# Sparse attention after a routed FFN: row statistics three batches ahead, GpSimd's step in another order, the value eviction behind the next rows' normalisation

## The chip, the cores and the metric

The kernel runs on one core of a Trainium2 chip. Its engines are TensorE (PE, with its weight loads shown apart as PEld), VectorE (DVE), ScalarE (ACT), GpSimd (POOL) and SyncE (SP, which here only issues DMAs). Each engine works through its own queue in program order and waits on semaphores. The metric is the device time of one execution in microseconds; smaller is better. 0.5% of it, 2.6 us, is about what a measurement can tell from no change.

## What is computed

The input x is 16 batches of 256 rows of 128 numbers, float32. Four blocks follow each other, each as x = x + block(layernorm(x)): linear attention, a routed FFN (8 experts, one per row), sparse attention, and the same FFN again. The change touches the third block and one line that both FFNs use:

```
def _L0_attn_b_ref(x, w_qkv, b_qkv, w_o, b_o, w_iq, b_iq, w_ik, b_ik, w_iw, b_iw):
    qkv = x @ w_qkv.T + b_qkv
    Q, K, V = jnp.split(qkv, 3, axis=-1)
    Q, K = (_rope(Q), _rope(K))
    iq = (x @ w_iq.T + b_iq).reshape(B, S, IDX_HEADS, IDX_DIM)
    ik = x @ w_ik.T + b_ik
    iw = x @ w_iw.T + b_iw
    head_scores = jax.nn.relu(jnp.einsum('bqhd,bkd->bhqk', iq, ik))
    index_scores = jnp.einsum('bhqk,bqh->bqk', head_scores, iw)
    _, top_idx = jax.lax.top_k(index_scores, k)            # k = 32 of 256 keys
    ...                                                     # keys outside the 32 get -inf
    logits = jnp.einsum('bqd,bkd->bqk', Q, K) * scale + attn_bias
    attn = jax.nn.softmax(logits, axis=-1)
    return jnp.einsum('bqk,bkd->bqd', attn, V) @ w_o.T + b_o
```

The FFN sends each row to the expert with the largest of 8 logits, computes relu(x W1 + b1) W2 + b2 there and multiplies by the gate.

## The kernel before

The rows are 32 tiles of 128 (two tiles, C = 2, are one batch), all kept in X. Every engine has its own program, written out by hand; the order of the code is the order of its queue. The kernel has five parts: linear attention (to about 75 us), routing, the first expert phase (to 193 us), sparse attention (195 to about 412 us), routing and the second expert phase (to the end).

**Expert phases.** 39 incidences of a tile and an expert run as a pipeline (L605, L819, L1156). VectorE handles incidence j - 2 at base j: it takes half of the hidden evictions (L1179), multiplies mask and gate (gm, L1171), adds the bias (yb, L1185) and adds the result to the row (L1191), which releases the tile's store: of SP to x2 in the first phase (L360), of GpSimd to out in the second (L433). The tile numbers are in registers, loaded from the table ti (L297, called by loaded) where opens (L306) says so: at base 2, at base 32 and at every eighth base. On VectorE the bases run to 40, and the last group of values, loaded at base 32, already reaches to the last incidence.

**Sparse attention** is a software pipeline over 16 batches. A step s works on several batches at once:

- GpSimd (L477 on) gathers rows of a batch from x2 in their old order (gather_x, L441, two DMAs), forms the inverse deviations rs2 (inverse_std, L451: a small addition, then a power), multiplies the projections by cosine (L481) and sine (L483), adds two pairs of index-head scores (add_heads, L466, once per tile, each after ScalarE's weighting L934), adds the two rotated halves to qr (L488) and adds the output bias to X (L493).
- VectorE (L1270 on) finishes the index scores (L1274 with head_sum, L1280), adds the mask penalty to the logits (mask_logits, L1288), runs the top-32 search as four rounds i = 0 to 3 of MAX8 and MATCH_REPLACE (L1329, L1332), and beside these rounds (beside(i)) does the row work: xf_b (L1262, rows for the next router) and shifts (L1237, nb = -mean times rs2, for the next batch) after round 0; attended (L1245, L1250) and spread_x2 (L1210, statistics of the batch two ahead) after round 2; spread_x3 (L1217) and aggregate_both (L1229) after round 3.
- ScalarE (L876 on) evicts the projections (projected, L888; pair 3 is the last rotated key half and vb, the values, L891), takes the exponential (L901), evicts the turned probabilities prT (L910), evicts iw (L915), normalises the next batch's rows (xb, L864), evicts the index scores in four pieces (rel, L927), weights two of the heads (L934), turns the found keys into the penalty pen (L944).
- TensorE (L652 on) projects (L660, L663), turns the probabilities (L670), multiplies them by vb (L724), then computes index scores (L679), the logits (L734), and the router's parts.

Buffers are in pairs, so the eviction of vb for batch b waits until TensorE has multiplied with the vb of batch b - 2 (semaphore PV), which happens in the same step.

Of the kernel before, what the change touches and what calls it, by code (L numbers as in the profile page):

```python
# [10 lines left out]
ALU = mybir.AluOpType  # L11
# [3 lines left out]
P = 128  # L15
B, S, D = 16, 256, 128
# [15 lines left out]
KEEP_ROUTE, KEEP_GATHER = 32, 60  # L32
AHEAD = 8
# [86 lines left out]
def build(nc, x, w_attn, w_idx, w_experts, b1_cols, b2, w_router, cols, b_out, b_o, b_iw, b_r, consts, out):  # L120
    with ExitStack() as ctx:  # L121
# [184 lines left out]
        def opens(st, lag):  # L306

            return (st.base - HEAD) % TURN == 0 or st.base == lag or st.base == T
# [61 lines left out]
        def _(pool):  # L370
# [80 lines left out]
            def inverse_std(u):  # L451

                r = u % 2
                lo, hi = (0 if u + 2 < B else C), (2 * C if u >= 2 else C)
                pool.wait_ge(b_["mv"], u + 3)
                after(pool, b_["xb"], min(u + 1, B))
                after(pool, tails[1]["xf"], u - 3)
                pool.tensor_tensor(vpe2[r][:, lo:hi], mv2[r][:, lo:hi, 1], eps[:, lo:hi], ALU.add).then_inc(b_["ve"], 1)
                pool.wait_ge(b_["ve"], u + 3)
# [13 lines left out]
            gather_x(1)  # L473
            inverse_std(-2)
            gather_x(2)
            inverse_std(-1)
            for s in range(B + 2):  # L477
                b, r = s, s % 2
                if b < B:
                    pool.wait_ge(b_["pje"], 8 * b + 7)  # L480
# [10 lines left out]
                if b < B:  # L491
                    pool.wait_ge(b_["xb"], b + 1)
                    pool.tensor_tensor(X[:, b * C:(b + 1) * C, :], X[:, b * C:(b + 1) * C, :],  # L493
                                       bo_bc[:, :].unsqueeze(1).to_broadcast([P, C, D]), ALU.add).then_inc(b_["xo"], 1)
                if b + 3 < B:
                    gather_x(b + 3)
# [249 lines left out]
        def _(act):  # L746
# [110 lines left out]
            def normalise_b(st, lag):  # L857
# [4 lines left out]
                for c in range(C):  # L862
                    at = bass.ds(b * C + c, 1)
                    ins = act.activation(xb[r][:, c, :], X[:, at, :].rearrange("p a d -> p (a d)"), ACT.Identity,  # L864
                                         scale=rs2[r][:, c:c + 1], bias=nb[r][:, c:c + 1])
# [10 lines left out]
            for st in (Step(s) for s in range(B + 4)):  # L876
                b, r = st.item(0), st.slot(0, 2)

                def projected(pair):

                    act.wait_ge(b_["pj"], 5 * b + pair + 1)
                    for i in (2 * pair, 2 * pair + 1):
# [28 lines left out]
                if st.on(0, B):  # L911
                    projected(3)
# [41 lines left out]
        def _(dve):  # L954
# [249 lines left out]
            def spread_x2(st):  # L1204

                b, r = st.item(-2), st.slot(-2, 2)
                alone(dve, b_["x"][r], 16 * C * (st.lap(-2, 2) + 1), passed["dve"])
# [11 lines left out]
            def aggregate_both(st):  # L1219
# [3 lines left out]
                if st.on(-2, B):  # L1223
                    alone(dve, b_["st"], C * (u + 3), passed["dve"])
# [164 lines left out]
```

## Time and profile before

| | |
|---|---|
| time, median of 3 runs | 526.47 us (526.26 to 528.31) |
| the profiled execution's own time | 526.44 us, of which 524.6 us are the span of the trace |
| busy: PE, DVE, ACT, POOL | 437.1, 381.6, 336.1, 288.2 us of the span |
| sparse attention: first gather issued, last xf | 195.6 us, 409.3 us |
| one step of it, from batch 3 on | 11.82 us |

A view names instructions by engine, line and operation with the tile written and the tiles read. In a timeline each line has the start, the duration, the engine, the line of the kernel and, in brackets, how long the engine had been idle and what released it. A duration includes time in which an instruction has been issued and stands still inside its engine.

### The profile page before, as it was taken

Reading aid. Unit: us, or ns where it says so; the run is one execution under the profiler, and the core shown is the slowest. Engines: PE = TensorE matmul, PEld = TensorE weight load, DVE = VectorE, ACT = ScalarE, POOL = GpSimd, SP = SyncE. Lnnn points to the kernel's source line nnn. Section 1 sums busy time; section 2 is a strip of 40 time slices with the busy share of each in tenths; the row PEclk is TensorE's granted clock in tenths of the full one; section 3 lists DMA queues with packets and bytes.
Section 4 is the critical chain, followed back from the end, with each engine's and each line's share of the span. In section 5 each row is a group of like instructions: output and inputs, shape, how many; then the busy total and the mean of one; then the engine's idle time right before and its main releaser. Section 6 shows DMA issues by size and latency. Waiting matters only on the chain. (4 is left out here: it accounts for less than half of the span.)

```text
span 524.6 us, 11633 instructions
## 1 busy us (share of the span) xinstructions
PE 437.1 (83%) x3048; PEld 379.5 (72%) x3048; DVE 381.6 (73%) x1501; ACT 336.1 (64%) x934; POOL 288.2 (55%) x329
## 2 busy tenths in 40 slices
PE   2689994999999887888899999888966589999990
PEld 1579883988998876566677766666644589988990
DVE  5799985736666641699999999999997646666570
ACT  1468872156676633888888888888872117666750
POOL 4764441077430005888877887878650037677751
PEclk9999996799999989999999999999986599999997
DMA  8942232134331101001111111111001213222210
GB/s 243 289 155 72 71 91 62 2 91 115 103 89 33 32 30 32 10 12 31 31 31 37 48 39 32 31 32 32 20 22 40 21 32 109 73 80 81 62 42 15
DMA packets 45070, 32.42 MB, mean 62 GB/s; under 512 B 13524, under 2 KB 39508, under 8 KB 45012
## 3 DMA queue, kind: packets, MB, share of 16 engines
q1 hardware_dynamic: 39892, 19.11, 13.0%
q0 software_dynamic: 5120, 12.62, 8.9%
q8 instruction: 26, 0.43, 0.3%
q14 instruction: 32, 0.26, 0.2%
HBM read 19.10 MB, written 12.62 MB: 60 GB/s over the span
## 5 line engine op out<-in xcount | busy, mean ns | idle before, releaser
L427 POOL DMA_INDIRECT big<-rows,gidx x64 | 61.5, 961 | 56.6 <-DVE gidx L1147 28.2
L639 PE MATMUL bank<-WE,hT 128*128 x624 | 83.6, 277 | 7.4 <-ACT hT L847 6.1
L629 PE MATMUL bank<-X,w 128*128 x624 | 83.4, 277 | 1.1 <-DVE hT L1179 0.4
L639 PEld LDWEIGHTS bank<-WE,hT 128*128 128x128 f32 x624 | 75.9, 192 | 9.5 <-issue 9.4
L629 PEld LDWEIGHTS bank<-X,w 128*128 128x128 f32 x624 | 75.8, 192 | 3.1 <-issue 3.0
L660 PE MATMUL bank<-xbT,WB 128*128 128x256 f32 x224 | 59.2, 394 | 13.1 <-ACT xbT L872 8.6
L1179 DVE TENSOR_SCALAR hT<-bank,w 128x128 f32<-128x128 f32 x156 | 47.6, 347 | 22.0 <-PE bank L629 10.9
L839 ACT ACTIVATE w<-WE 128x644 f32 x78 | 57.2, 734 | 3.8 <-DVE big L1191 3.3
L447 POOL DMA_INDIRECT X<-x,pidx x32 | 31.6, 988 | 48.7 <-DMA x<-big 41.2
L660 PEld LDWEIGHTS bank<-xbT,WB 128*128 128x128 f32 x224 | 38.7, 189 | 25.1 <-ACT iq L888 10.9
L834 ACT ACTIVATE X<-bank 128x128 f32<-128x128 f32 x64 | 17.7, 277 | 59.1 <-PE bank L620 59.1
L847 ACT ACTIVATE hT<-bank,w 128x128 f32<-128x128 f32 x156 | 48.3, 364 | 9.4 <-PE bank L629 9.4
L1332 DVE MATCH_REPLACE8 wk<-m,wk 128x256 f32<-128x256 f32 x128 | 51.3, 408 | 0.0
L1329 DVE MAX8 m<-wk 128x8 f32<-128x256 f32 x128 | 47.5, 412 | 0.0
L433 POOL DMA_INDIRECT out<-big,gidx x32 | 31.3, 978 | 17.1 <-DVE big L1191 10.7
L1191 DVE SCALAR_TENSOR_TENSOR big<-yb,gm,big 128x128 f32 x78 | 27.6, 353 | 16.4 <-DVE yb L1185 14.1
L466 POOL TENSOR_TENSOR head_sum<-big 128x256 f32<-128x256 f32 x32 | 23.5, 736 | 27.7 <-ACT big L934 27.7
L679 PE MATMUL bank<-ik,iq 64*128 64x256 f32 x256 | 37.8, 402 | 0.7 <-ACT big L927 0.7
L927 ACT ACTIVATE big<-bank 128x512 f32<-128x512 f32 x64 | 34.7, 594 | 1.1 <-PE bank L679 1.0
L1185 DVE TENSOR_TENSOR yb<-bank,w 128x128 f32<-128x128 f32 x78 | 22.6, 290 | 13.0 <-PE bank L639 12.7
L514 PE MATMUL bank<-cst 128*128 128x128 f32 x188 | 28.6, 326 | 2.5 <-DVE big L1191 2.5
L514 PEld LDWEIGHTS bank<-cst 128*128 128x128 f32 x188 | 28.0, 175 | 2.7 <-DVE big L1191 2.7
(161 smaller groups left out, 1033.0 us busy)
## 6 DMA issues: line engine op xcount, KB each, us to landing
WE<-w_experts SPq DMA_DIRECT2D x2, 2048.0 KB, 11.4
rows<-xf SPq DMA_DIRECT2D x32, 128.0 KB, 2.1
rows<-X SPq DMA_DIRECT2D x32, 128.0 KB, 2.6
X<-x SPq DMA_DIRECT2D x4, 512.0 KB, 6.7
x<-big SPq DMA_DIRECT2D x32, 64.0 KB, 1.5
big<-rows,gidx POOLq DMA_INDIRECT x64, 2.8
WB<-w_idx SPq DMA_DIRECT2D x1, 640.0 KB, 5.8
WE<-b SPq DMA_DIRECT2D x1, 512.0 KB, 12.7
```

The lines of the kernel that those rows point to most:

```text
L427: pool.indirect_dma_start(xg[:, j, :], None, rows_dram[n], bass.IndirectOffsetOnAxis(ap=gidx[:, j:j + 1], axis=0)).then_inc(f["g"][j % G_R ...
L514: pe.transpose(where, ident, ident)
L629: mm = pe.matmul(bank[r + 2 * (k // 2)][:, k % 2 * P:(k % 2 + 1) * P], w1[st.slot(1, 4)][:, k * P:(k + 1) * P], moving, start=True, stop=True)
L639: mm = pe.matmul(bank[4 + r][:, 0:D], hT[r][:, k, :], WE[:, bass.ds(expert[(s - 2) % TURN], 1), W2_AT + k * D:W2_AT + (k + 1) * D].rearran ...
L660: mm = pe.matmul(to, WB[:, i * D:(i + 1) * D], xbT[r][:, :], start=True, stop=True)
L679: mm = pe.matmul(bank[h % 2][:, h // 2 * S:(h // 2 + 1) * S], iq[r][lo:lo + IDX_DIM, h // 2, c * P:(c + 1) * P], ik[r][lo:lo + IDX_DIM, :] ...
L839: act.activation(w1[st.slot(0, 4)][:, :], WE[:, bass.ds(expert[st.base], 1), 0:W1_LEN].rearrange("p a w -> p (a w)"), ACT.Copy).then_inc(f ...
L847: act.activation(hT[r][:, k, :], bank[r][:, k * P:(k + 1) * P], ACT.Relu, bias=w1[st.slot(1, 4)][:, B1_AT + k:B1_AT + k + 1]).then_inc(f[" ...
L927: act.activation(rel[r][:, c, i::2, :], bank[i][:, :].rearrange("p (h k) -> p h k", h=2), ACT.Relu).then_inc(b_["rel"], 1)
L1179: dve.tensor_scalar(hT[r][:, k, :], bank[2 + r][:, k % 2 * P:(k % 2 + 1) * P], w1[st.slot(1, 4)][:, B1_AT + k:B1_AT + k + 1], 0.0, ALU.add ...
L1329: dve.max(m8[:, c, :], wk[r][:, c, :]).then_inc(b_["v"], 1)
L1332: dve.match_replace(wk[r][:, c, :], m8[:, c, :], wk[r][:, c, :], NEG).then_inc(b_["v"], 1)
```

## The change

There are four edits.

1. **Rows are prepared one batch sooner.** A constant LEAD = 3 takes the place of 2: gather_x, the statistics (spread_x2, aggregate_both) and inverse_std of a batch run one step earlier; VectorE's nb is formed two batches ahead instead of one, and shifts and xf_b stand after round 1 instead of round 0. Before the loop three batches are prepared instead of two.
2. **GpSimd's step has another order**: power, gathers, bias on X, cosine, sine, rotation sum, both head sums. Before: cosine, sine, head sum, rotation sum, head sum, power, bias, gathers.
3. **ScalarE evicts vb after iw and xb** instead of before them.
4. **opens** gets the condition st.base <= T, so the load of tile numbers at VectorE's base 40 falls away in both expert phases.

```
+LEAD = 3
...
         def opens(st, lag):
-            return (st.base - HEAD) % TURN == 0 or st.base == lag or st.base == T
+            return st.base <= T and ((st.base - HEAD) % TURN == 0 or st.base == lag or st.base == T)
...
             gather_x(0)
             gather_x(1)
+            inverse_std(-3)
+            gather_x(2)
             inverse_std(-2)
-            gather_x(2)
-            inverse_std(-1)
+            gather_x(3)
             for s in range(B + 2):
                 b, r = s, s % 2
+                inverse_std(s - 1)
+                if b + LEAD + 1 < B:
+                    gather_x(b + LEAD + 1)
                 if b < B:
+                    pool.wait_ge(b_["xb"], b + 1)
+                    pool.tensor_tensor(X[:, b * C:(b + 1) * C, :], X[:, b * C:(b + 1) * C, :],
+                                       bo_bc[:, :].unsqueeze(1).to_broadcast([P, C, D]), ALU.add).then_inc(b_["xo"], 1)
                     pool.wait_ge(b_["pje"], 8 * b + 7)
...
-                    add_heads(b, r, 0)
                     pool.wait_ge(b_["rp"], 2 * (b + 1))
                     after(pool, b_["S"], C * (b - 1))
                     pool.tensor_tensor(qr[r][:, :, :], qk[r][:, 0:2, :], qk[r][:, 2:4, :], ALU.add).then_inc(b_["qr"], 1)
+                    add_heads(b, r, 0)
                     add_heads(b, r, 1)
-                inverse_std(s)
...
-                if b + 3 < B:
-                    gather_x(b + 3)
+            inverse_std(B + 1)
...
                 if st.on(0, B):
-                    projected(3)
+                    projected(3, (0,))
                     act.wait_ge(b_["pj"], 5 * (b + 1))
...
                 if st.on(-1, B):
                     normalise_b(st, -1)
+                if st.on(0, B):
+                    projected(3, (1,))
...
-            for u in (-2, -1):
+            for u in range(-LEAD, 0):
                 spread_x2(Step(u))
                 aggregate_both(Step(u))
-            shifts(Step(0), 0)
+                if u + 1 < 0:
+                    shifts(Step(u + LEAD), 0)
...
-                    if i == 0 and st.on(3, B):
+                    if i == 1 and st.on(3, B):
                         xf_b(st)
-                    if i == 0 and st.on(-1, B):
-                        shifts(st, -1)
+                    if i == 1 and st.on(-2, B):
+                        shifts(st, -2)
                     if i == 2 and st.on(2, B):
                         attended(st)
-                    if i == 2 and st.on(-2, B):
+                    if i == 2 and st.on(-LEAD, B):
                         spread_x2(st)
```

GpSimd's queue from its first gathers of sparse attention to the first head sums, before (L447 gathers, L460 power, L481 cosine, L483 sine, L466 head sums, L488 rotation sum, L493 bias on X):

```order
L447 DMA X<-x,pidx 128x128 x4
L458 TENSOR_TENSOR vpe_0<-mv_0,eps 128x2
L460 TENSOR_TENSOR rs_0<-vpe_0,mhalf 128x2
L447 DMA X<-x,pidx 128x128 x2
L458 TENSOR_TENSOR vpe_1<-mv_1,eps 128x2
L460 TENSOR_TENSOR rs_1<-vpe_1,mhalf 128x2
L481 TENSOR_TENSOR big<-big,cst 128x512
L483 TENSOR_TENSOR big<-big,cst 128x512
L466 TENSOR_TENSOR head_sum<-big 128x256
L488 TENSOR_TENSOR qr<-big 128x512
L466 TENSOR_TENSOR head_sum<-big 128x256
```

The same place in the changed kernel, from the power of the second batch on (L448 gathers, L486 bias, L489 and L491 cosine and sine, L495 rotation sum, L467 head sums):

```order
L459 TENSOR_TENSOR vpe_0<-mv_0,eps 128x2
L461 TENSOR_TENSOR rs_0<-vpe_0,mhalf 128x2
L448 DMA X<-x,pidx 128x128 x2
L459 TENSOR_TENSOR vpe_1<-mv_1,eps 128x2
L461 TENSOR_TENSOR rs_1<-vpe_1,mhalf 128x2
L448 DMA X<-x,pidx 128x128 x2
L486 TENSOR_TENSOR X<-X,bo_bc 128x256
L489 TENSOR_TENSOR big<-big,cst 128x512
L491 TENSOR_TENSOR big<-big,cst 128x512
L495 TENSOR_TENSOR qr<-big 128x512
L467 TENSOR_TENSOR head_sum<-big 128x256 x2
```

Behind the second batch's power stood the first cosine; now two gathers, a power and the bias stand between them, and the rotation sum stands ahead of both head sums.

ScalarE's queue in a middle step, before, from the turned probabilities to the first index scores:

```order
L910 ACTIVATE prT<-bank 128x512
L888 ACTIVATE big<-bank,COL 128x256
L891 ACTIVATE vb<-bank 128x256
L915 ACTIVATE iw<-bank 128x8
L864 ACTIVATE xb<-X,nb,rs_1 128x128 x2
L927 ACTIVATE big<-bank 128x2x256 x2
```

And now:

```order
L912 ACTIVATE prT<-bank 128x512
L890 ACTIVATE big<-bank,COL 128x256
L917 ACTIVATE iw<-bank 128x8
L866 ACTIVATE xb<-X,nb,rs_0 128x128 x2
L893 ACTIVATE vb<-bank 128x256
L931 ACTIVATE big<-bank 128x2x256 x2
```

The eviction of vb moved behind three instructions and is now the last one ahead of the index scores.

VectorE's queue at the end of an expert phase, before, from the result of the last incidence but one to the end:

```order
L1191 SCALAR_TENSOR_TENSOR big<-yb1,gm1,big 128x128
L297 TENSOR_LOAD ti
L1171 ISA
L1171 TENSOR_TENSOR gm0<-big,mine 128x1
L1185 TENSOR_TENSOR yb0<-bank4,w1_2 128x128
L1191 ISA
L1191 SCALAR_TENSOR_TENSOR big<-yb0,gm0,big 128x128
```

And now:

```order
L1195 SCALAR_TENSOR_TENSOR big<-yb1,gm1,big 128x128
L1175 ISA
L1175 TENSOR_TENSOR gm0<-big,mine 128x1
L1189 TENSOR_TENSOR yb0<-bank4,w1_2 128x128
L1195 ISA
L1195 SCALAR_TENSOR_TENSOR big<-yb0,gm0,big 128x128
```

The load of tile numbers between the last two incidences is gone.

## Rows read from the trace of the kernel before

**Rows 1.** End of the second expert phase: timelines (start, us, engine, what).

```profile
510.29 2.24 PE L639 MATMUL bank<-WE,hT 128*128 x16
514.07 0.16 DVE L1171 TENSOR_TENSOR gm<-big,mine 128x1 f32<-128x1 f32 x1 [1.83 <-issue]
512.51 0.96 POOL L433 DMA_INDIRECT out<-big,gidx  x1 [0.82 <-DVE big L1191]
515.26 0.96 POOL L433 DMA_INDIRECT out<-big,gidx  x1 [1.78 <-DVE big L1191]
```

**Rows 2.** End of the first expert phase: VectorE's timeline.

```profile
191.96 0.16 DVE L1171 TENSOR_TENSOR gm<-big,mine 128x1 f32<-128x1 f32 x1 [1.82 <-issue]
```

**Rows 3.** Start of sparse attention: timelines of GpSimd, VectorE and ScalarE.

```profile
205.03 0.72 POOL L460 TENSOR_TENSOR rs<-vpe,mhalf 128x2 f32<-128x2 f32 x1
209.18 1.27 POOL L481 TENSOR_TENSOR big<-big,cst 128x512 f32<-128x512 f32 x1 [3.42 <-ACT big L888]
224.28 0.91 POOL L466 TENSOR_TENSOR head_sum<-big 128x256 f32<-128x256 f32 x1
216.74 0.75 DVE L1329 MAX8 m<-wk 128x8 f32<-128x256 f32 x2
226.79 0.53 ACT L901 ACTIVATE lg<-lg,lmin 128x256 f32<-128x256 f32 x1
```

**Rows 4.** A middle step: ScalarE's timeline.

```profile
312.94 0.39 ACT L891 ACTIVATE vb<-bank 128x256 f32<-128x256 f32 x1 [0.89 <-PE bank L724]
314.08 1.09 ACT L927 ACTIVATE big<-bank 128x512 f32<-128x512 f32 x2
318.38 0.91 ACT L944 ACTIVATE pen<-wk,far 128x256 f32<-128x256 f32 x2
324.77 0.38 ACT L891 ACTIVATE vb<-bank 128x256 f32<-128x256 f32 x1 [0.89 <-PE bank L724]
```

**Rows 5.** Index scores on TensorE and their eviction: the middle step, then batch 15.

```profile
312.84 1.13 PE L679 MATMUL bank<-ik,iq 64*128 64x256 f32 x8
383.77 1.13 PE L679 MATMUL bank<-ik,iq 64*128 64x256 f32 x8
385.01 1.08 ACT L927 ACTIVATE big<-bank 128x512 f32<-128x512 f32 x2 [0.69 <-PE bank L679]
```

**Rows 6.** A middle step: VectorE's timeline.

```profile
311.00 0.15 DVE L1237 SCALAR_TENSOR_TENSOR nb<-mv,rs 128x2 f32<-128x2 f32 x1
312.51 0.75 DVE L1329 MAX8 m<-wk 128x8 f32<-128x256 f32 x2
317.40 1.02 DVE L1274 SCALAR_TENSOR_TENSOR wk<-big,iw,head_sum 128x256 f32<-128x256 f32 x1
318.92 0.42 DVE L1288 CUSTOM_DVE_ANT_0 lg<-bank,pen 128x256 f32<-128x256 f32 x1 [0.50 <-ACT pen L944]
```

**Rows 7.** A middle step: GpSimd's timeline.

```profile
308.89 0.82 POOL L493 TENSOR_TENSOR X<-X,bo_bc 128x256 f32<-128x256 f32 x1
309.88 1.04 POOL L447 DMA_INDIRECT X<-x,pidx  x1 [0.17 <-issue]
312.20 1.27 POOL L481 TENSOR_TENSOR big<-big,cst 128x512 f32<-128x512 f32 x1
313.43 1.27 POOL L483 TENSOR_TENSOR big<-big,cst 128x512 f32<-128x512 f32 x1
316.19 0.72 POOL L466 TENSOR_TENSOR head_sum<-big 128x256 f32<-128x256 f32 x1 [1.49 <-ACT big L934]
316.87 1.26 POOL L488 TENSOR_TENSOR qr<-big 128x512 f32<-128x512 f32 x1
```

**Rows 8.** VectorE beside back-to-back GpSimd work, near the kernel's start.

```profile
11.28 4.73 DVE L1004 TENSOR_SCALAR v<-mv 128x8 f32<-128x8 f32 x1
14.75 1.12 POOL L388 IOTA tile_tab<- 128x1024 bf16 x1
```

**Rows 9.** The step that starts the last search: VectorE's timeline.

```profile
391.28 0.89 DVE L1280 SCALAR_TENSOR_TENSOR wk<-big,iw,wk 128x256 f32<-128x256 f32 x1
```

More of the change, by code:

```diff
@@ L453, in inverse_std @@
                 r = u % 2
-                lo, hi = (0 if u + 2 < B else C), (2 * C if u >= 2 else C)
-                pool.wait_ge(b_["mv"], u + 3)
-                after(pool, b_["xb"], min(u + 1, B))
+                lo, hi = (0 if u + LEAD < B else C), (2 * C if u >= 2 else C)
+                pool.wait_ge(b_["mv"], u + LEAD + 1)
+                after(pool, b_["xb"], min(u + LEAD - 1, B))
                 after(pool, tails[1]["xf"], u - 3)
                 pool.tensor_tensor(vpe2[r][:, lo:hi], mv2[r][:, lo:hi, 1], eps[:, lo:hi], ALU.add).then_inc(b_["ve"], 1)
-                pool.wait_ge(b_["ve"], u + 3)
+                pool.wait_ge(b_["ve"], u + LEAD + 1)
                 pool.tensor_tensor(rs2[r][:, lo:hi], vpe2[r][:, lo:hi], mhalf[:, 0, lo:hi], ALU.pow).then_inc(b_["rs"], 1)
@@ L864, in normalise_b @@
                     ins = act.activation(xb[r][:, c, :], X[:, at, :].rearrange("p a d -> p (a d)"), ACT.Identity,
-                                         scale=rs2[r][:, c:c + 1], bias=nb[r][:, c:c + 1])
+                                         scale=rs2[(b - LEAD) % 2][:, c:c + 1], bias=nb[r][:, c:c + 1])
                 ins.then_inc(b_["xb"], 1)
@@ L877, in _, with projected @@
                 b, r = st.item(0), st.slot(0, 2)
-                def projected(pair):
+                def projected(pair, which=(0, 1)):
                     act.wait_ge(b_["pj"], 5 * b + pair + 1)
-                    for i in (2 * pair, 2 * pair + 1):
+                    for i in (2 * pair + w for w in which):
                         src = bank[2 + pair % 2][:, i % 2 * S:(i % 2 + 1) * S]
@@ L1204, in spread_x2 @@
             def spread_x2(st):
-                b, r = st.item(-2), st.slot(-2, 2)
-                alone(dve, b_["x"][r], 16 * C * (st.lap(-2, 2) + 1), passed["dve"])
-                alone(dve, b_["mv"], b, passed["dve"])
+                b, r = st.item(-LEAD), st.slot(-LEAD, 2)
+                dve.wait_ge(b_["x"][r], 16 * C * (b // 2 + 1))
+                after(dve, b_["mv"], b)
                 for c in range(C):
@@ L1222, in aggregate_both @@
                 after(dve, tails[1]["xf"], u - 3)
-                if st.on(-2, B):
-                    alone(dve, b_["st"], C * (u + 3), passed["dve"])
+                if st.on(-LEAD, B):
+                    dve.wait_ge(b_["st"], C * (u + LEAD + 1))
                 if st.on(2, B):
@@ L1258, in xf_b @@
                 after(dve, tails[1]["store"][r], 32 * st.lap(3, 2))
-                dve.wait_ge(b_["rs"], b + 5)
+                dve.wait_ge(b_["rs"], b + LEAD + 3)
                 u = (st.base - 1) % 2
@@ L1317, in beside @@
                         spread_x3(st)
-                    if i == 3 and (st.on(2, B) or st.on(-2, B)):
+                    if i == 3 and (st.on(2, B) or st.on(-LEAD, B)):
                         aggregate_both(st)
```

9 lines of the change are left out of this document (3 added, 6 removed).

## The prediction

> **What bounds the kernel now.** I read the times by part first, then the timelines of each engine in the parts that the change touches. No engine is full over the span, so what counts is in each part the chain that closes a step. In the expert phases it is short at the change: VectorE stands idle for 1.8 us ahead of the last incidence, in both phases [rows 1, 2]. In sparse attention a middle step takes 324.77 - 312.94 = 11.83 us [rows 4], and that step repeats some 14 times. The reader is to see a loop through two engines. TensorE's index scores start at 312.84 and ScalarE starts to evict them at 314.08 [rows 4, 5]; from there ScalarE runs without a gap through weighting, xbT, the penalty (318.38) and the first exponential; then TensorE runs without a gap from turning the probabilities to the next index scores. VectorE waits 0.50 us for the penalty and its instruction before that takes 1.02 us [rows 6]: the same add starts 317.40 while GpSimd's rotation sum runs until 316.87 + 1.26 = 318.13, and ends 0.29 after it [rows 7]. So VectorE has about 1.0 us to spare in a step. GpSimd idles 1.49 us ahead of a head sum [rows 7].
>
> **Part by part.**
>
> *The load of tile numbers at base 40.* It is an instruction fewer on VectorE, twice. In the second phase TensorE's last product is done at 510.29 + 2.24 = 512.53, and the gate product, ready to run long before, starts at 514.07 [rows 1]. Without the load VectorE waits for TensorE only, so its result comes 1.5 us sooner. GpSimd would then be asked at 513.7; its DMA before started at 512.51 and two of its DMA starts are some 1.3 apart (309.88 and two of them end the pair at 312.20 [rows 7] gives 1.2), so the last one starts at 513.8 instead of 515.26: -1.5. Behind it nothing changes. In the first phase the same idle time of 1.82 stands [rows 2], the last store waits for it, and all gathers wait for the stores: -1.6. Sum -3.0, and I find nothing that could take it back: the values are in registers from base 32.
>
> *Preparing three batches before the loop.* This is paid by GpSimd in front. Its queue after the second batch's power, done at 205.03 + 0.72 = 205.75, held the first cosine, which began at 209.18 after 3.42 of waiting for ScalarE [rows 3]. Now stand there: two gathers of 2.3 each (309.88 to 312.20) plus 0.15 of issue, the third power with its addition 1.0, and the bias on X at 309.88 - 308.89 = 0.99 [rows 7]. That sums to 6.8, so the first cosine starts at 212.55, 3.4 late. Cosine and sine at 1.24, rotation sum 1.25, two head sums 0.7 each give the second head sum's end at 217.8. VectorE's search then starts at 219.2 instead of 216.74 [rows 3]. GpSimd's next turn is full too: power 1.0, gathers 2.45, bias 1.0, 3.7 for the rotation, 1.4 for the head sums, together 9.6, so the second batch's head sums are ready at 227.4 where they were at 224.28 + 0.91 = 225.19 [rows 3]. VectorE needs them for its add, two mask passes lie behind that, and the second exponential, at 226.79 now [rows 3], comes at 229.1 to 229.7. From there ScalarE and TensorE, the loop above, are late by 2.3 to 2.9; I take 2.5. One turn later GpSimd has its power, gathers and bias done by about 232, when ScalarE's projections, late by 2.5 themselves, come in, so the loss is paid once. Bounds: 1.3, if the late penalty alone counts (ScalarE's place in its own queue hides the rest), and 3.5, if the first head sum's 3.4 goes through whole.
>
> *The new order on GpSimd, middle steps.* The sequence around the step boundary is nearly the old one: head sum, power, gathers, bias, cosine. Cosine still starts at 312.20. The rotation sum moves into the idle 1.49 us: 314.70 to 315.96, ahead of the head sum at 316.19 [rows 7]. TensorE asked for it a step later anyway. VectorE's add at 317.40 is then not held up and would be over by about 317.9, but its next instruction waits for the penalty at 318.92 all the same [rows 6]: nothing gained. Gathers and statistics come a step earlier; who waited for them had no idle time here, so nothing either.
>
> *nb and xf behind round 1.* nb moves from 311.00 by one round, the 1.44 us to the next MAX8 at 312.51 with nb's own time, to 312.44. There GpSimd's cosine runs, 312.20 to 313.47 [rows 6, 7]. nb has two inputs in SBUF like the add at 317.40, which stood still for just such a GpSimd instruction, so I expect it to stand until 313.5: 1.0 us, and VectorE has 1.0 us to spare. That is tight, and ScalarE idles 0.89 us a step besides [rows 4]. I take 0; bounds 0 and 0.3 a step, 0 to +4 in all.
>
 GPSIMD Engine Reference, section "Instruction dispatch", of the Trainium skill adds that GpSimd's cores go on to the next instruction without waiting for each other unless a semaphore stands between. By that the port might not come free between cosine and sine, and nb would stand until 314.7; this is the second rival below.
>
> *vb behind iw and xb.* vb waits 0.89 us for TensorE's product with the old values [rows 4]; iw and xb, some 0.9 together, fit into that wait. It looks like a gain of 0.9 a step. But what follows is the eviction of the index scores, and TensorE has them only then: with batch 15 there is no xb, ScalarE idles 0.69 us, and still starts 385.01 - 383.77 = 1.24 after TensorE began, just as 314.08 - 312.84 = 1.24 in a middle step [rows 4, 5]. Two chains of equal length meet there and one is shortened. I take 0; the bounds are 0 and -0.3 a step (vb's own slot), 0 to -4.
>
> *End of sparse attention.* The add at 391.28 took 0.89 [rows 9] where GpSimd's bias on X of batch 15 ran beside it. That bias now stands before batch 15's cosine. VectorE's last search is the chain there, so -0.4.
>
> **The sum.** -3.0 + 2.5 + 0 + 0 - 0.4 = -0.9. Against the profiled execution's own 526.44 that gives 525.5; the median, 526.47, is the same number for this purpose. About 0.5%, 2.6 us, is what a measurement here can tell from no change.
>
> **The rivals.**
>
> *First rival: the start is cheaper or a step gets shorter.* If VectorE and ScalarE absorb half of GpSimd's lateness at the start (1.3 in place of 2.5) and the vb edit gives 0.1 a step (1.4), the time is 526.4 - 3.0 + 1.3 - 0.4 - 1.4 = 522.9. For it: the lengths 1.24 and 1.24 are equal to 0.02 only. Against: batch 15 shows the floor without xb. Chance 0.17.
>
> *Second rival: cosine and sine hold VectorE as one block.* For it: near the start VectorE's instruction of 11.28 stood 4.73 us, to 16.01, through the boundary of two GpSimd instructions at 14.75 and beyond [rows 8]. Then nb stands until 313.43 + 1.27 = 314.70, 2.2 us, 1.2 more than VectorE has to spare. The mask comes 1.1 late, which ScalarE, with idle time behind the exponentials, passes on in part; the penalty is late by 0.1. That is 0.1 to 0.4 a step, and the same at the start once, 1. I take 0.15 x 14 + 1 = 3: 528.5. Chance 0.22.
>
> *Third rival, slower: the rotation sum holds VectorE as well.* The block then ends at 315.96 instead of 314.70. It decides from the point where nb is held for more than about 2.2 us, because then the last round of the search ends after ScalarE's turn for the penalty at 318.38 and ScalarE, the loop itself, waits. Price: 3.45 - 2.2 = 1.25 a step, 17 in all: 542. Against: the rotation sum waits for the sine's own completion, a gap in which VectorE can enter. Chance 0.05.
>
> *Fourth: it doesn't do what it says.* If the load at base 40 was not what VectorE stood for, the 3.0 stay: 528.5. Against: the idle time has no releaser but "issue", twice alike [rows 1, 2]. Chance 0.04.
>
> **How the numbers follow.** The forecast has 0.52, the rivals 0.17, 0.22, 0.05 and 0.04. The predicted time is 525.5. The forecast with its own bounds reaches from 524.3 to 527.5; the first rival goes down to 522.9, the second and fourth lie at 528.5 and up to 530. Range 522.8 to 530. Faster by over 0.5% means below 523.8: the first rival, 0.17. Slower by over 0.5% means above 529.1: the third rival and a third of the second and fourth, 0.14. Within: 0.69.
>
> **What would show it.** The gate product of the last incidence at 0.2 us behind the instruction before it, in both phases. The step's length 11.8 in the middle; 12.0 or more speaks for the second rival, 13 for the third, 11.7 or less for the first. nb's duration near 1 us (2.2 in the second rival). ScalarE's idle time gone from vb and standing ahead of the index scores' eviction, 1.22 to 1.25 behind TensorE's start. The first cosine 6.8 us behind the end of the second batch's power (3.4 before), and the second exponential 33.7 behind the first gather's issue (31.2 before). Wrong at the root would be a middle step that changes by more than 0.3.

## The result, and the profile after

The changed kernel takes 544.79 us (median of 10; 539.41 to 546.59), the kernel before on the same chip 528.52 us (526.17 to 530.15, 10 runs). The ratio is 1.031, 95% interval 1.027 to 1.034: slower by 16.3 us, outside the range and on the side to which I had given 0.14. The profiled execution of the changed kernel is one of its longer ones (548.45 us; span 546.6), and further down the executions of e1 (eight from 526.8 to 530.9, two near 542) and of e3 (three near 533.5, two near 542.5) fall in two groups, of which the ratios take the first, while e3's profile shows the second.

All of the loss lies in sparse attention. From the first gather of X to the first instruction of the second route 204.2 us pass before (195.61 to 399.82) and 228.9 after (194.04 to 422.93). I use this part length below, because what lies ahead of it differs by over 3 us from one profile to the next: with the loads gone, the first gather is issued at 193.93 us in e6 and at 197.28 in e13. ScalarE's evictions of vb, at 312.94 and 324.77 before [rows 4], give the step: in the middle it is 14.17 us instead of 11.83. They stand in the timeline of ScalarE after (columns in this and the next timelines: start us, busy us, engine, line, operation, out<-in, and in brackets the idle time before and what ended it):

```profile
311.99 0.88 ACT L866 ACTIVATE xb<-X,nb,rs 128x128 f32<-128x128 f32 x2
312.97 0.38 ACT L893 ACTIVATE vb<-bank 128x256 f32<-128x256 f32 x1
314.05 1.08 ACT L931 ACTIVATE big<-bank 128x512 f32<-128x512 f32 x2 [0.70 <-PE bank L681]
...
320.69 0.91 ACT L948 ACTIVATE pen<-wk,far 128x256 f32<-128x256 f32 x2 [0.49 <-DVE wk L1338]
...
327.14 0.38 ACT L893 ACTIVATE vb<-bank 128x256 f32<-128x256 f32 x1
```

The idle time has left vb and stands ahead of the index scores' eviction, as forecast; new is that ScalarE's penalty waits for VectorE's search. Timeline of VectorE in the same step:

```profile
312.84 3.62 DVE L1267 TENSOR_SCALAR xf<-X,mv,rs 128x128 f32<-128x128 f32 x2
316.38 0.69 DVE L1242 SCALAR_TENSOR_TENSOR nb<-mv,rs 128x2 f32<-128x2 f32 x1
```

and of GpSimd:

```profile
307.87 0.35 POOL L459 TENSOR_TENSOR vpe<-mv,eps 128x4 f32<-128x4 f32 x1 [1.03 <-DVE mv L1233]
308.30 1.03 POOL L461 TENSOR_TENSOR rs<-vpe,mhalf 128x4 f32<-128x4 f32 x1
309.53 1.04 POOL L448 DMA_INDIRECT X<-x,pidx  x1 [0.19 <-issue]
310.87 0.95 POOL L448 DMA_INDIRECT X<-x,pidx  x1 [0.30 <-issue]
311.84 0.75 POOL L486 TENSOR_TENSOR X<-X,bo_bc 128x256 f32<-128x256 f32 x1
312.53 1.28 POOL L489 TENSOR_TENSOR big<-big,cst 128x512 f32<-128x512 f32 x1
313.76 1.27 POOL L491 TENSOR_TENSOR big<-big,cst 128x512 f32<-128x512 f32 x1
315.11 1.26 POOL L495 TENSOR_TENSOR qr<-big 128x512 f32<-128x512 f32 x1
316.33 0.72 POOL L467 TENSOR_TENSOR head_sum<-big 128x256 f32<-128x256 f32 x1
```

The reader is to lay the three over each other. xf is asked 0.31 us behind the cosine's start; its first half takes 2.29 us, to 315.13, when the sine is over. The second takes 1.41, to 316.45, which is the end of the rotation sum. nb is asked just behind the start of the head sum and ends with it, at 317.07. Together 4.31 us for three instructions that take 0.74 when GpSimd doesn't compute. All xf instructions of the kernel, by one line of the profile (durations ns min/median/max), before and after:

```profile
L1262 DVE TENSOR_SCALAR xf<-X,mv,rs x32: 249/341/455, 239.6 to 409.5; 128x128 f32<-128x128 f32 x32
```

```profile
L1267 DVE TENSOR_SCALAR xf<-X,mv,rs x32: 249/1409/2746, 242.1 to 432.6; 128x128 f32<-128x128 f32 x32
```

So much for the stall; why it comes back in each step is in the first GpSimd row: the power's addition now waits 1.03 us for VectorE's mv. Power, gathers, bias and cosine follow at a fixed distance behind VectorE's statistics, and VectorE's xf follows them at a fixed distance too (mv 307.41, xf 312.84; cosine 312.53). A stall of VectorE makes GpSimd late by as much, so they meet at the same place in the next step. Busy time of each engine by stretch (columns PE, PEld, DVE, ACT, POOL busy us (instructions), granted TensorE clock, DMA share, GB/s), before and then after:

```profile
234.00:360.00 126.00, 113.30 (x678) 86.88 (x676) 118.50 (x491) 111.69 (x309) 100.38 (x109) 1.00 0.13 34
```

```profile
240.00:366.00 126.00, 99.26 (x570) 72.77 (x569) 124.52 (x409) 96.34 (x254) 82.36 (x90) 0.97 0.10 29
359.00:368.00 9.00, 8.35 (x28) 5.95 (x28) 8.83 (x37) 5.59 (x15) 3.38 (x5) 0.62 0.11 31
```

VectorE does 409 instructions in 124.5 busy us instead of 491 in 118.5: it is the bound now, with stalls that read as work. TensorE idles more, and in one step its granted clock is 0.62 over 9 us, between the levels of 1.2 and 2.4 GHz. That step, from vb at 355.47 to vb at 371.50, is 16.0 us long.

The step lengths account for the growth of the part in this profile. Sum of the 15 steps 197.97 us against 174.87: the first three +1.0, eight of 13.3 to 14.2 us +17.9, the slow-clock step +4.2, the last three 0. With +1.5 ahead of the first vb (first gather to vb 14.94 instead of 13.39) that is 24.6 of the 24.7 by which the part grew. The median execution is 3.7 us shorter than the profiled one, and no profile shows where.

### The profile page after: what moved, and what is told of

The parts are those of the page before. It is cut to its first block and busy times, and to the rows that moved or that the text cites. A ratio compares the mean times of both kernels' runs of the same rounds, so it can differ in the third digit from the quotient of the medians.

```text
span 546.6 us, 11648 instructions
## 1 busy us (share of the span) xinstructions
PE 445.3 (81%) x3048; PEld 382.3 (70%) x3048; DVE 410.7 (75%) x1501; ACT 340.2 (62%) x934; POOL 288.4 (53%) x331
## 5 line engine op out<-in xcount | busy, mean ns | idle before, releaser
L662 PE MATMUL bank<-xbT,WB 128*128 128x256 f32 x224 | 63.6, 420 | 11.1 <-ACT iq L890 7.2
L662 PEld LDWEIGHTS bank<-xbT,WB 128*128 128x128 f32 x224 | 42.7, 206 | 23.1 <-ACT iq L890 12.4
L448 POOL DMA_INDIRECT X<-x,pidx x32 | 31.6, 987 | 47.7 <-DMA x<-big 39.8
L467 POOL TENSOR_TENSOR head_sum<-big 128x256 f32<-128x256 f32 x32 | 23.4, 731 | 39.2 <-ACT big L938 39.1
L1267 DVE TENSOR_SCALAR xf<-X,mv,rs 128x128 f32<-128x128 f32 x32 | 41.2, 1326 | 0.0
L1195 DVE SCALAR_TENSOR_TENSOR big<-yb,gm,big 128x128 f32 x78 | 27.5, 353 | 16.0 <-DVE yb L1189 14.2
L938 ACT ACTIVATE big<-big,iw 128x256 f32<-128x256 f32 x64 | 29.1, 508 | 0.6
```

What stands on the lines that cost most here:

```text
L662: mm = pe.matmul(to, WB[:, i * D:(i + 1) * D], xbT[r][:, :], start=True, stop=True)
L1267: ins = dve.tensor_scalar(xf[r][:, c, :], one_tile(b, c), mv2[u][:, C + c, 0:1], rs2[u][:, C + c:C + c + 1], ALU.subtract, ALU.mult)
```

## The experiments

Each was timed against the kernel before on the same chip. "Part" is the length from the first gather to the second route in its profile (204.2 before, 228.9 after); "hold" is xf and nb together in a middle step, beyond the 0.74 us that they need.

**e1, xf alone back.**

```diff
-                    if i == 1 and st.on(3, B):
+                    if i == 0 and st.on(3, B):
                         xf_b(st)
                     if i == 1 and st.on(-2, B):
                         shifts(st, -2)
```

> Only the two normalisations of xf go back behind the first round of the search; nb stays behind the second, and everything else is as changed. Theory P (VectorE's small instructions are each held by a GpSimd instruction on the shared port; the two xf instructions cost 3.6 us a step there and 0.6 in the old place): xf is back at 0.3 each beside power and gathers, nb alone meets the cosine and stands 1.0 us, or 2.2 if it also loses to the sine. The step is 11.8 to 12.4 us, the time 525 to 533, that is 12 to 20 below the changed kernel. Rival Q (the step grew because GpSimd's own order or the earlier gathers delay the chain, whatever VectorE does): stays within 3 us of the changed kernel's 545.

530.73 us, ratio 1.002 (0.998 to 1.006). Steps are 11.82, hold 0.84, part 210.6. In the middle nb stands 0.48, to the cosine's end at 306.84, and GpSimd doesn't wait for mv:

```profile
303.92 1.09 DVE L1267 TENSOR_SCALAR xf<-X,mv,rs 128x128 f32<-128x128 f32 x2
...
306.38 0.48 DVE L1242 SCALAR_TENSOR_TENSOR nb<-mv,rs 128x2 f32<-128x2 f32 x1
```

The two xf instructions, moved by one round, carry 14 of the 16 us. Theory P stands, rival Q falls. One step in the profile is 16.0 us long here too, at a clock of 0.70 to 0.77; without it the part would be 4 shorter. Just ahead of that step xf's second half stands 3.19 us, and GpSimd waits 2.38 for mv, this once.

**e2, nb alone back** (the opposite line of the same edit).

> The opposite half: nb goes back behind the first round, xf stays behind the second. Theory P: xf's two instructions still stand 3.6 us, nb's 0.69 is gone, so a step is 13.5 instead of 14.2 us and the time about 0.7 x 13 = 9 us below the changed kernel, 534 to 538. A rival by which nb alone is the trouble (it is the one with two inputs in SBUF, the one that the prediction counted): 525 to 530.

538.09 us, ratio 1.021 (1.016 to 1.025), part 217.2. Steps 13.54, hold 2.94: xf 3.11 and nb 0.57, so xf's two instructions still stand, and GpSimd waits 0.40 for mv. The time is just above the expected 534 to 538.

**e3, both back.**

```diff
-                    if i == 1 and st.on(3, B):
+                    if i == 0 and st.on(3, B):
                         xf_b(st)
-                    if i == 1 and st.on(-2, B):
+                    if i == 0 and st.on(-2, B):
                         shifts(st, -2)
```

> Both go back behind the first round; three batches ahead, the loads, GpSimd's new order and ScalarE's vb stay. Theory P: the rest of the change is worth what the prediction said, -0.9, so 0.994 to 1.001 of the kernel before (525 to 529). Rival Q: 540 or more.

533.63 us, ratio 1.011 (1.006 to 1.016). A miss for my 525 to 529. Its profile is of the execution that took 542.63 us. VectorE:

```profile
309.51 3.75 DVE L1267 TENSOR_SCALAR xf<-X,mv,rs 128x128 f32<-128x128 f32 x2
313.19 0.15 DVE L1242 SCALAR_TENSOR_TENSOR nb<-mv,rs 128x2 f32<-128x2 f32 x1
```

and GpSimd:

```profile
308.98 0.96 POOL L448 DMA_INDIRECT X<-x,pidx  x1 [0.30 <-issue]
309.97 0.76 POOL L486 TENSOR_TENSOR X<-X,bo_bc 128x256 f32<-128x256 f32 x1
310.69 1.26 POOL L489 TENSOR_TENSOR big<-big,cst 128x512 f32<-128x512 f32 x1
311.92 1.26 POOL L491 TENSOR_TENSOR big<-big,cst 128x512 f32<-128x512 f32 x1
313.26 1.27 POOL L495 TENSOR_TENSOR qr<-big 128x512 f32<-128x512 f32 x1
```

xf's second half (3.20 us) is asked 0.1 us into the bias and stands through bias, cosine and sine, until the gap of 0.08 us ahead of the rotation sum, which waits for the sine's result. GpSimd again waits for mv (1.92), steps are 13.77. So it isn't the place behind the second round that is bad as such: xf is caught behind the first round too when it falls into GpSimd's row of four, and in this profile the wait for mv keeps it there. No profile was kept of an execution near 533.5, so what its 5 us above the kernel before consist of isn't shown; that xf can stand through all three is shown by e1 as well (the 3.19 us above).

**e4, the loads alone**, on the kernel before.

```diff
-            return (st.base - HEAD) % TURN == 0 or st.base == lag or st.base == T
+            return st.base <= T and ((st.base - HEAD) % TURN == 0 or st.base == lag or st.base == T)
```

> The kernel before with the last loads of tile numbers gone, nothing else. The prediction's term: -3.0 us. Rival (TensorE's clock): since the clock-keeping transposes no longer fall right, the first two steps' projections run at 0.83 of the clock, 1.4 us longer each, and half of the gain in the first phase comes back: -1.5 to -2.0. Rival (the load isn't what VectorE stood for): 0.

526.32 us, ratio 0.997 (0.994 to 1.000): 1.7 less, where the clock rival had 1.5 to 2.0. The interval still holds my 3.0 and nearly reaches 0, so the time alone doesn't choose. TensorE at the start of sparse attention; before first:

```profile
192.93 8.28 PE L514 MATMUL bank<-cst 128*128 128x128 f32 x60 [2.50 <-DVE big L1191]
203.61 0.44 PE L691 MATMUL bank<-cst,xb 128*128 128x128 f32 x2 [2.40 <-ACT xb L864]
204.52 3.62 PE L660 MATMUL bank<-xbT,WB 128*128 128x256 f32 x14 [0.47 <-ACT xbT L872]
```

```profile
192.38 6.77 PE L514 MATMUL bank<-cst 128*128 128x128 f32 x60 [0.94 <-DVE big L1191]
203.13 0.44 PE L691 MATMUL bank<-cst,xb 128*128 128x128 f32 x2 [3.98 <-ACT xb L864]
204.04 5.09 PE L660 MATMUL bank<-xbT,WB 128*128 128x256 f32 x14 [0.47 <-ACT xbT L872]
```

With 0.94 us of idle time ahead of them instead of 2.50, the 60 transposes take 6.77 us instead of 8.28 and are over earlier; TensorE then idles 3.98 us and the first projections take 5.09. The part is 206.0 long, 1.8 more than before: between these two profiles the first phase's gain is gone by the first step. A caution belongs to it. Ahead of sparse attention e5, e9, e14 and e15 have the same code as the kernel before, loads included, and their first projections take 5.14, 4.98, 3.62 and 5.17 us. So the low clock at this place also comes with the loads in place, and how much of their gain it takes in a median execution isn't shown.

**e8 and e13, loads with more clock-keeping transposes.** e8 has 80, e13 has 92:

```diff
-KEEP_ROUTE, KEEP_GATHER = 32, 60
+KEEP_ROUTE, KEEP_GATHER = 32, 92
```

> The kernel before with the last loads of tile numbers gone and 80 clock-keeping transposes ahead of sparse attention in place of 60. Without the loads the 60 run at full clock from 192.38 to 199.15, TensorE idles 3.98 us ahead of the first xb and the granted clock falls to 0.86 in the first step's projections, 5.09 us in place of 3.62. Theory C (that is why only 1.7 of 3.0 us came out): the 20 more end at about 201.4, ahead of the first xb, the projections are back at 3.6 and the time is 3.0 us below the kernel before. Rival (the 1.3 is lost elsewhere): as the loads alone, 1.7 below.

> The kernel before without the last loads of tile numbers, and 92 clock-keeping transposes in place of 60. At 0.112 us each they close TensorE's idle time of 1.76 us ahead of the first xb to about 0.4. Theory C (the clock falls in that idle time): the first projections take 3.6 us instead of 5.1, the part from the first gather to the route is 204.2 us long as in the kernel before instead of 205.9, and the time is 3.0 below the kernel before, ratio 0.9943, and 1.5 below the loads alone. Rival: the projections get faster and the part stays 205.9 long, or they stay slow.

e8: 525.75 us, ratio 0.992 (0.990 to 0.995); but TensorE idles 1.76 us, the projections still take 5.11 and the part is 205.8, so its profile contradicts what I expected of it. e13: 525.77, ratio 0.995 (0.993 to 0.997), and its profile is what theory C had asked for:

```profile
194.60 10.26 PE L514 MATMUL bank<-cst 128*128 128x128 f32 x92 [0.94 <-DVE big L1191]
205.31 0.44 PE L691 MATMUL bank<-cst,xb 128*128 128x128 f32 x2 [0.45 <-ACT xb L864]
206.22 3.62 PE L660 MATMUL bank<-xbT,WB 128*128 128x256 f32 x14 [0.47 <-ACT xbT L872]
```

Idle time 0.45, projections 3.62, part 204.2, granted clock 1.00 from 190 to 232 (with the loads alone it is 0.83 from 200 to 210). Between the profiles of e4 and e13, which differ only in the number of transposes, the clock makes the 1.8 us. The times of e4, e8 and e13 (526.32, 525.75, 525.77) lie too close to tell them apart.

**e5, e14 and e15, the move alone**, on the kernel before: both instructions, nb alone, xf alone. GpSimd's order, batches ahead, loads and vb stay.

```diff
-                    if i == 0 and st.on(3, B):
+                    if i == 1 and st.on(3, B):
                         xf_b(st)
-                    if i == 0 and st.on(-1, B):
+                    if i == 1 and st.on(-1, B):
                         shifts(st, -1)
```

> The kernel before with xf and nb moved behind the second round of the search, nothing else: GpSimd's order, batches ahead, loads and vb are as before. Theory P: the cosine (0.2 us ahead of xf) and the sine hold xf's two instructions for 2.3 us in place of 0.6; VectorE had about 1.0 us to spare in a step, so steps are 12.4 to 13 us and the time 535 to 545. In the old order GpSimd gets its power after ScalarE's last head sum. Rival L (the loop VectorE's statistics -> power -> gathers -> bias -> cosine -> xf needs the new order to close): steps of 11.8 to 12.0, 528 to 531.

> The kernel before with nb alone moved behind the second round. The prediction's own case: nb is asked 0.2 us behind the cosine's start and stands 1.0 us, to the cosine's end, VectorE has that to spare, steps stay at 11.83: ratio 0.998 to 1.003. If it also loses to the sine it stands 2.3 us and steps grow by 0.5 to 1.2: 535 to 545. At the start nb also stands in front of the third batch's xb, which costs up to 5 once.

> The kernel before with xf alone moved behind the second round. Its second instruction stands until the cosine's end, 1.65 us for both in place of 0.59, and nothing behind it stands: VectorE's step is longer by 1.06, about what it has to spare: 0 to 0.3 a step, 528.5 to 533. If xf carries the whole loss of the move: 545 or more.

e5: 552.53 us, ratio 1.043 (1.037 to 1.049), worse than the whole change and above my 535 to 545. e14: 540.78, ratio 1.026 (1.022 to 1.031), far above the 0.998 to 1.003 of the prediction's own case. e15: 535.91, ratio 1.015 (1.009 to 1.020). The sum of the two alone, 4.1%, is what both together cost. e5's profile in a middle step, VectorE, then GpSimd, then ScalarE:

```profile
302.05 1.65 DVE L1262 TENSOR_SCALAR xf<-X,mv,rs 128x128 f32<-128x128 f32 x2
303.62 1.23 DVE L1237 SCALAR_TENSOR_TENSOR nb<-mv,rs 128x2 f32<-128x2 f32 x1
```

```profile
302.34 1.27 POOL L481 TENSOR_TENSOR big<-big,cst 128x512 f32<-128x512 f32 x1
303.56 1.27 POOL L483 TENSOR_TENSOR big<-big,cst 128x512 f32<-128x512 f32 x1
```

```profile
304.89 0.88 ACT L864 ACTIVATE xb<-X,nb,rs 128x128 f32<-128x128 f32 x2 [1.37 <-DVE nb L1237]
```

Steps are 13.17. They are long for another reason than in the changed kernel. Here GpSimd never waits for mv in the middle steps; but nb is made for the very next batch, and ScalarE's xb, which stands ahead of the eviction of the index scores, waits 1.37 us for it. So a late nb delays ScalarE at once. With nb made two batches ahead, as in the changed kernel, no xb waits for it. In e14 nb stands 1.06, the 1.0 that I had forecast, and the middle steps are 11.97: nb alone costs 0.15 a step there. Its 12 us come from elsewhere. At the start nb, asked beside the end of the second gather, stands 2.80 until the sine is over, and the third batch's xb waits 3.41 for it: the second step is 18.0 us long instead of 12.0 (17.2 in e5). Two later steps are 13.4, nb 2.28 and xb's wait 1.6 in each. The changed kernel makes nb a batch earlier and is spared this (11.45 there). In e15 xf stands 2.18 and GpSimd waits for mv (0.41), so the loop through mv closes in the old order as well; steps are 12.50. My expectation, 0 to 0.3 a step, was too low. Rival L, by which the loop needs the new order, falls with e15 and not with e5.

**e6 and e12, a wait between cosine and sine**, in the changed kernel and in e5.

```diff
                                        ALU.mult).then_inc(b_["rp"], 1)
+                    pool.wait_ge(b_["rp"], 2 * b + 1)
                     pool.tensor_tensor(qk[r][:, 2:4, :], qk[r][:, 2:4, :], const("sin")...
```

> The changed kernel with one wait more: GpSimd's sine waits until its own cosine is complete, as its rotation sum already waits for both. If VectorE can only get in where GpSimd has such a gap (consecutive GpSimd instructions form a block), the first xf instruction now ends with the cosine, the second with the sine, nb with the rotation sum: the stall falls from 4.3 to about 3.5 us and the time to 535 to 540. If VectorE loses to one GpSimd instruction per instruction whatever the gap, or loses all alike: as the changed kernel, 541 to 546.

> The kernel before with xf and nb behind the second round, and GpSimd's sine waiting for its own cosine. Without that wait VectorE's second xf instruction ends at the cosine's end, nb is asked just behind the sine's start and stands 1.23; steps are 13.17 and the time 552.5. Theory G (VectorE gets in only at a gap between two GpSimd instructions, which a wait on GpSimd's own last result opens): nb gets into the gap of 0.07 us ahead of the sine, stands 0.15, steps are 12.0 to 12.3, time 535 to 541. If the gap doesn't matter: 550 to 555.

e6: 531.56 us, ratio 1.005 (1.002 to 1.007). A wait *added* takes 13 us off the changed kernel. VectorE, then GpSimd:

```profile
302.87 2.40 DVE L1268 TENSOR_SCALAR xf<-X,mv,rs 128x128 f32<-128x128 f32 x2
305.20 0.15 DVE L1243 SCALAR_TENSOR_TENSOR nb<-mv,rs 128x2 f32<-128x2 f32 x1
```

```profile
302.58 1.27 POOL L489 TENSOR_TENSOR big<-big,cst 128x512 f32<-128x512 f32 x1
303.92 1.27 POOL L492 TENSOR_TENSOR big<-big,cst 128x512 f32<-128x512 f32 x1
305.27 1.28 POOL L496 TENSOR_TENSOR qr<-big 128x512 f32<-128x512 f32 x1
```

The wait costs GpSimd 0.1 us and leaves a gap ahead of the sine. xf's first half now ends at the cosine's end (1.07 us instead of 2.29), the second at the sine's, and nb slips through ahead of the rotation sum. Hold 1.81 instead of 3.57, steps 12.40. I had expected 3.5 us of stall and 535 to 540; nb's getting in free made it better. e12: 543.08, ratio 1.027 (1.022 to 1.031), 9.5 less than e5; nb 0.15 instead of 1.23 and steps 12.09, both as expected. The time is above my 541, and the profile has two steps of 15.7 and 15.2 us in the middle; in both, xb first waits 1.8 for nb, and then the granted clock is low (0.50 from 292 to 297, 0.66 from 379 to 384).

**e7, the cosine behind nb**, in the changed kernel.

```diff
                     pool.wait_ge(b_["pje"], 8 * b + 7)
+                    pool.wait_ge(b_["nb"], min(b + 3, B))
+                    after(pool, tails[1]["xf"], b - 2)
```

> The changed kernel with one wait more on GpSimd: its cosine waits until xf and nb of the same step are done. Theory P with the loop (VectorE's statistics release GpSimd's power, the cosine follows at a fixed distance and meets xf again in each step): xf is back at 0.6 us, nb at 0.15, GpSimd starts its cosine about 1 us later than it could, and has that to spare; steps of 11.8 to 12.0 us, time 526 to 531. Rival Q (VectorE's stall is a symptom; GpSimd's queue is too long since the gathers and the power stand in front of the cosine): steps get longer still, 548 or more.

526.34 us, ratio 0.993 (0.991 to 0.996): faster than both kernels, the gain of the loads included. GpSimd, then VectorE:

```profile
315.13 1.28 POOL L491 TENSOR_TENSOR big<-big,cst 128x512 f32<-128x512 f32 x1 [0.58 <-DVE nb L1244]
```

```profile
309.50 0.42 DVE L1296 CUSTOM_DVE_ANT_0 lg<-bank,pen 128x256 f32<-128x256 f32 x1 [1.07 <-ACT pen L950]
...
314.33 0.59 DVE L1269 TENSOR_SCALAR xf<-X,mv,rs 128x128 f32<-128x128 f32 x2
314.84 0.15 DVE L1244 SCALAR_TENSOR_TENSOR nb<-mv,rs 128x2 f32<-128x2 f32 x1
```

GpSimd gives up 0.58 us a step and VectorE gets 3.57 back. The middle steps are 11.83, one like the other, with the clock at 1.00 from 240 to 366; VectorE waits 1.07 us for the penalty, so ScalarE and TensorE bound the step as before the change. Rival Q, by which VectorE's stall was a symptom, expected 548 or more.

**e9, vb alone**, on the kernel before: vb behind iw and xb.

> The kernel before with ScalarE's eviction of vb behind iw and xb, nothing else. The prediction's term: 0, since the eviction of the index scores starts 1.24 us behind TensorE either way; step 11.83, ratio 0.998 to 1.002. Its bound: -0.3 a step, -4 in all, 0.992.

528.61 us, ratio 1.000 (0.998 to 1.003), steps 11.83: the term of 0 holds within 0.3%.

**e10 and e11, the start.** e10 is e7 with 80 transposes; e11 is e10 with the third power, the fourth gather and the first bias behind the first batch's rotation and head sums.

> The changed kernel with GpSimd's cosine behind nb, and 80 clock-keeping transposes in place of 60. The middle steps stay 11.83. If the clock's 1.3 to 1.5 us counts here too: 1.3 below the kernel with the cosine behind nb alone, 525. If GpSimd's queue ahead of the first cosine sets the start in this kernel, faster projections end earlier and wait: no change, 526.3.

> As the one before, and at the start GpSimd takes the first batch's rotation and head sums ahead of the third power, the fourth gather and the first bias. Theory: the prediction's +2.5 at the start is this queue, so 2 to 2.5 us come back: 522.5 to 524. Rival: VectorE's first search is held by the same work a step later, 0 to 1 come back.

e10: 525.64 us, ratio 0.995 (0.991 to 0.998), no different from e7; its projections take 3.62 (TensorE idles 0.84 ahead of them), part 205.0. e11: 531.23, ratio 1.005 (1.003 to 1.008), where I had expected 522.5 to 524. The first cosine is 3.7 us earlier (12.44 behind the first gather instead of 16.11), but the second is 4.3 later (30.28 instead of 25.98), and the second step is 18.6 us; in it ScalarE's penalty waits 5.58 for VectorE's search. GpSimd's work was only put in front of something more urgent. Of the two places, the queue ahead of the first cosine is the cheaper one.

## Why the prediction was wrong, and where it was right

**The step that failed: "nb and xf behind round 1 ... I take 0; bounds 0 and 0.3 a step, 0 to +4 in all."** It has one instruction stand 1.0 us, all of it inside VectorE's spare time. The runs show three that stand 4.31 us together, 3.57 more than they need, and a step longer by 2.34. Three things were wrong in it.

It costed nb and left xf out. xf stands ahead of nb on VectorE, is two instructions, and is just as open to GpSimd: the sum needed three stalls and had one. nb's own forecast was good in most steps of the case that it was made for (1.06 us in e14 against 1.0, 2.28 in two of them).

It let a stall end where GpSimd's instruction ends. That was right at some borders (nb in e1 and e14, xf's second half in e5, all at the cosine's end) and wrong at others: xf's first half stands through cosine and sine in the changed kernel, its second half through bias, cosine and sine in e3. The second rival had this, on the ground of [rows 8], at 3 us. (Its 2.2 us is 314.70 - 312.44 = 2.26, and the third rival's 3.45 is 315.96 - 312.44 = 3.52; neither changes the account. The forecast's own reach, 524.3 to 527.5, was narrower than its terms, of which this one alone allowed +4.)

It treated VectorE's spare time as a fixed allowance and GpSimd's cosine as fixed in time. The size of the spare time was about right. In the new order, without stalls, VectorE's step is 14.17 - 3.57 = 10.60 us; adding the hold of e2, e3 and e6 (2.94, 3.16, 1.81) gives 13.54, 13.76 and 12.41, and their steps are 13.54, 13.77 and 12.40. The spare time is 11.83 - 10.60 = 1.23, where I read 1.0. What I didn't see is that GpSimd comes to wait for VectorE's mv once VectorE is late by more than that, and then meets it again each time (the changed kernel, e2, e3, e6, e15). Where nb is made one batch ahead (e5, e14), the delay goes through xb's wait for nb instead.

The third rival, 542 with a chance of 0.05, came nearest in time and named the right engine to become the bound, ScalarE's penalty waiting for it. Its mechanism was that the block ends at the rotation sum; in the trace no single instruction stands so long, but the second xf instruction stands for the rotation sum by itself. I argued against it with the gap in which VectorE can enter. The gap is real, and xf's first half uses it, only to leave the second at the next door.

**The loads, -3.0.** The gate product of the last incidence comes at once in both phases: GpSimd's last two DMAs to out are 1.27 us apart, 536.00 and 537.27, instead of 2.75 [rows 1]. In the first phase VectorE's last result starts at 190.96 instead of 192.53, the one before it at 189.78 in both profiles, and the first gather is 1.57 earlier. Between the profiles of the kernel before and e4 the gain of the first phase is then lost to TensorE's clock (e4, e13); in time the loads alone gave 1.7. I had written that I found nothing that could take it back.

**The start, +2.5.** Its two signs came out: the first cosine 6.65 us behind the end of the second batch's power (forecast 6.8), the second exponential 33.7 us behind the first gather (forecast 33.7). But the clock has its share in them. Between e10 and e13, which have the loads and full clock in common, the fourth vb is 1.3 us later behind the first gather (47.71 against 46.43). By this pair of profiles the term was 1.3, the lower bound.

**vb, 0**: e9 agrees within 0.3%. **The end, -0.4**: from the last vb to the route 15.47 us in e10 against 15.95 in e13, -0.5.

With xf and nb put out of the cosine's way (e10) the rest of the change makes a part of 205.0 us against 204.2 of e13, +0.8. Of the whole change the loads are the only part that pays, and the step remains what it was.

## What to carry to other kernels

Before moving a small VectorE instruction, list every instruction that moves with it, lay each against GpSimd's row of work at the new place, and count one stall for each, not one for the group. Then ask two things. Who needs the moved instruction next: if that is the engine that closes the step, as ScalarE with nb in e5, the stall is paid there directly. And what releases GpSimd there: if it is the engine that will stall, the meeting repeats in every step. A wait that looks like a loss (0.1 us between two GpSimd instructions, or 0.6 us until VectorE is through) can buy back many times its price. An edit that shortens a phase can also end the work that kept TensorE's clock up; look at TensorE's idle time behind it, not only at the path.

## What the runs showed that I had not expected

VectorE can stand for three GpSimd instructions in a row: 3.20 us for a 128x128 instruction that takes 0.3 (e3, and 3.19 once in e1).

Where GpSimd waits for its own last result, a gap of 0.07 to 0.08 us, VectorE always got in. A count over the timelines of sparse attention, of xf and nb instructions that stood when a GpSimd instruction ended: at the sine's end, ahead of the rotation sum, all 46 got in, and at the cosine's end in e6 and e12, where the sine has the added wait, all 26. At the cosine's end without that wait (the changed kernel, e1, e2, e3, e5, e14, e15) 46 of 89 got in and 43 stood on through the sine. At the rotation sum's end, where the head sum follows without such a wait, xf's second half got in as well, in every middle step of the changed kernel and of e2. The moment of asking decides only part of it. The 18 asked at least 0.09 us before the cosine's start all stood on, and the 20 asked between 0.03 before and 0.22 after it all got in. From 0.23 on both occur: nb asked 0.23 to 0.25 behind the cosine's start in e14 stands 1.07 in most steps and 2.28 in two. In these runs the added wait made the outcome the same each time; without it, it wasn't.

Single steps with a granted clock of 0.50 to 0.77 over parts of them are 15.2 to 16.0 us long (the changed kernel, e1, e12). They occur in kernels whose VectorE is stalled; in e7, where TensorE is busy 114 of 126 us, there is none. That the stalls cause them is likely and not shown: e2, e3 and e6 have stalls in every middle step and keep a clock of 1.00 from 220 to 390.

At the start of sparse attention the projections took 5.1 us behind idle times of 1.76 and 3.98 us and 3.62 behind 0.45 and 0.84, the transposes ahead of them at full clock each time. With the loads in place and the transposes below full clock, they took 3.62 behind 2.40 (the kernel before, 0.83 granted from 193 to 202) and 2.64 (e14), but 5.17 behind 2.31 (e15) and 4.98 behind 1.37 (e9). Idle time alone doesn't tell it.
